# Self-attention: scores one slot ahead, transposed scores in two banks, one bank for the products with values, and loads of later stages moved into the first steps

**Profile.** How to read it: one execution, slowest core, us unless ns; L and a number is a source line. 1 busy time by engine, 2 the same in 40 slices (tenths; PEclk the granted TensorE clock), 3 DMA queues, 4 the chain that set the end, 5 groups by cost and what they waited for, 6 DMA issues and landing times. The chain is left out here.

```text
span 803.9 us, 24509 instructions
## 1 busy us (share of the span) xinstructions
PE 635.8 (79%) x8579; PEld 553.6 (69%) x8579; DVE 533.4 (66%) x1613; ACT 429.5 (53%) x958; POOL 258.3 (32%) x354
## 2 busy tenths in 40 slices
PE   2187877767749999999999999999751499999930
PEld 1165555545438888888988888888650499999930
DVE  3256656765455777888888889887754367777715
ACT  2155545544326666666666666666420377777720
POOL 2212221221021112333333333332234056767640
PEclk9999999999759999999999999999995699999975
DMA  8656456655124000000000000000004222222109
GB/s 261 171 132 147 106 140 151 150 147 130 31 79 198 9 9 16 19 20 20 20 21 20 20 20 20 14 14 12 12 22 86 48 73 75 74 73 70 52 8 313
DMA packets 81482, 60.36 MB, mean 75 GB/s; under 512 B 47552, under 2 KB 73793, under 8 KB 81168
## 3 DMA queue, kind: packets, MB, share of 16 engines
q1 hardware_dynamic: 70752, 48.10, 22.8%
q0 software_dynamic: 4544, 8.47, 3.4%
q10 hardware_dynamic: 6128, 3.02, 1.4%
HBM read 37.06 MB, written 23.41 MB: 75 GB/s over the span
## 5 line engine op out<-in xcount | busy, mean ns | idle before, releaser
L1168 POOL DMA_INDIRECT results_by_token<-ex_y,ex_dest x78 | 79.1, 1014 | 27.3 <-issue 25.2
L403 DVE TENSOR_REDUCE sa_z<-sa_ps_s 128x8 f32<-128x512 f32 x64 | 44.3, 691 | 62.4 <-PE sa_ps_s L494 60.3
L1279 PE MATMUL ex_o<-ex_w_now,ex_hT 128*128 128x128 f32 x624 | 75.7, 275 | 0.0
L1279 PEld LDWEIGHTS ex_o<-ex_w_now,ex_hT 128*128 128x128 f32 x624 | 72.8, 192 | 0.0
L827 DVE TENSOR_REDUCE ca_neg_max<-ca_st 128x8 f32<-128x512 f32 x64 | 43.3, 676 | 43.8 <-PE ca_st L1043 25.6
L712 POOL DMA_INDIRECT rows_by_expert<-ro_rows,ro_place_u x64 | 63.3, 989 | 22.4 <-issue 21.7
L1081 PE MATMUL ca_m<-ca_wo,ca_oT 128*128 128x128 f32 x512 | 63.8, 279 | 2.1 <-DVE ro_logits L915 2.1
L1192 ACT ACTIVATE ex_hT<-ex_h,ex_b_now 128x256 f32<-128x256 f32 x156 | 61.4, 473 | 4.0 <-PE ex_h L1268 3.5
L1268 PE MATMUL ex_h<-ex_xT_hi,ex_w_now 128*128 128x256 f32 x312 | 62.1, 297 | 1.3 <-DVE ex_xT_lo L1240 1.3
L756 ACT COPY ca_q<-ca_p 128x512 f32<-128x512 f32 x64 | 37.6, 588 | 47.6 <-PE ca_p L982 47.5
L1081 PEld LDWEIGHTS ca_m<-ca_wo,ca_oT 128*128 128x128 f32 x512 | 61.1, 195 | 2.4 <-issue 2.4
(11 more groups left out here) (198 smaller groups left out, 1812.8 us busy)
## 6 DMA issues: line engine op xcount, KB each, us to landing
sa_q_scratch<-sa_q_parts SPq DMA_DIRECT2D x64, 96.0 KB
sa_q_st<-sa_q_scratch SPq DMA_DIRECT2D x16, 384.0 KB, 3.8
sa_k_st<-sa_k_scratch SPq DMA_DIRECT2D x16, 384.0 KB, 4.6
ex_rows<-rows_by_expert SPq DMA_DIRECT2D x39, 130.0 KB, 2.3
w<-in_ff_w SPq DMA_DIRECT2D x2, 2048.0 KB, 10.1
co_both<-results_by_token SPq DMA_DIRECT2D x8, 512.0 KB, 7.8
ca_keys<-in_ctxT SPq DMA_DIRECT2D x16, 128.0 KB, 2.2
out_x<-x_sb ACTq DMA_DIRECT2D x8, 256.0 KB, 6.5
```

What stands on the lines that cost most here:

```text
L403: nc.vector.tensor_reduce(z[:, b % 2, :, MAX_ROW:MAX_ROW + G1], ps_s[b % 2][:, :].rearrange("p (a g k) -> p a g k", a=2, g=G1), axis=AX.X, ...
L1168: nc.gpsimd.indirect_dma_start(result_dram, at, y[:, q, h, :], None, bounds_check=TOPK * BATCH * SEQ - 1, oob_is_err=False)\
L1279: ins = nc.tensor.matmul(ps_o[q][:, h * P:(h + 1) * P], hT[:, q, c, h * P:(h + 1) * P], w2_now[:, (slot - 1) % SLOTS, c, :], start=(c == 0 ...
```

**Starting point.**

| what | before |
|---|---|
| time, median of 3 (lowest to highest) | 804.07 us (802.36 to 806.75) |
| the profiled execution's own time; its span | 805.75 us; 803.9 us |
| mean granted clock of TensorE | 0.931 of full speed |
| self-attention: first scores; last residual done | 38.2 us; 229.0 us |
| parts of the first step's q and k ready in SBUF | 16.3 us |
| issue of the fifteen later loads (2.7 MB in all) | 7.9 to 19.5 us |
| busy in 120 to 140 us: PE, DVE, ACT, of 20 us | 14.65, 14.02, 10.35 us |
| DMA share and rate, 12 to 20 us; 120 to 140 us | 1.04, 351 GB/s; 0.62, 153 GB/s |
| issue to landing of the k placement, median | 4.6 us |

**Reference program.**

```python
x = x + self_attention(layernorm(x))           # 16 query heads, 4 key heads of width 8, ALiBi bias
x = x + cross_attention(ctx, layernorm(x), ctx)   # 16 heads of 64, causal mask
x = x + experts(layernorm(x))                  # top 2 of 8 experts, hidden 512

# self_attention, of which each group of 4 query heads shares a key head
q, k, v = x @ Wq, x @ Wk, x @ Wv               # split into heads
a = softmax(q @ k.T * 8 ** -0.5 + slope * (pos_k - pos_q))
return (a @ v) @ Wo
```

**Modification.** The zeroing of the k scratch is issued ahead of the rest of x, and the fifteen loads of later stages are issued five at a time at the end of steps 0, 1 and 2. TensorE waits at first for three loads and not for nine. In the queue, the four writes of the output come before the eight writes of q and k parts, and for a step one later; the read that brings the output back comes after the eight. Scores are made one slot ahead (those of a step's first sequence in the last slot of the step before). The transposed scores alternate between two banks, and the products with values of all steps share one bank, with the product and the sums in different slots. Projections, their low parts, reciprocals, normalising, output product and residual move by one or a few slots.

```diff
@@ -135,8 +135,8 @@
     ps_t = pb("ps_t")
     ps_proj = pb("ps_proj")
     ps_s = [pb("ps_s0"), pb("ps_s1")]
-    ps_z, ps_st = pb("ps_z"), pb("ps_st")
-    ps_pv = [pb("ps_pv0"), pb("ps_pv1")]
+    ps_z, ps_pv = pb("ps_z"), pb("ps_pv")
+    ps_st = [pb("ps_st0"), pb("ps_st1")]
     s_wload = sem("sa_weights_loaded")
     s_prep = sem("sa_weights_split")
@@ -179,35 +179,31 @@
...
-    LOADS, LATER = 7, 15
+    LOADS, LATER = 6, 15
...
         def _(sp):
-            for dst, src in ((wq_raw[:, :], w["sa_wq"]), (wk_raw[:, :], w["sa_wk"])):
+            for dst, src in ((wq_raw[:, :], w["sa_wq"]), (wk_raw[:, :], w["sa_wk"]), (ident[:, :], w["ident"])):
                 sp.dma_start(dst, src).then_inc(s_qk, 16)
-            for dst, src in ((ident[:, :], w["ident"]), (z[:, :, :, :], w["sa_z"]),
-                             (q_rows[MAX_ROW:P, :], w["sa_q_rows"][MAX_ROW:P, :]),
-                             (k_rows[MAX_ROW:P, :], w["sa_k_rows"][MAX_ROW:P, :]), (wv[:, :], w["sa_wv"]),
-                             (ones_gd[:, :, :], w["sa_ones"]), (wo[:, :], w["sa_wo"])):
+            for dst, src in ((q_rows[MAX_ROW:P, :], w["sa_q_rows"][MAX_ROW:P, :]),
...
+                             (wv[:, :], w["sa_wv"]), (ones_gd[:, :, :], w["sa_ones"]), (wo[:, :], w["sa_wo"])):
                 sp.dma_start(dst, src).then_inc(s_wload, 16)
-            rest = slice(TPS * X_PARTS[-1], TILES)
-            sp.dma_start(x_sb[:, rest, :], x_dram[:, rest, :]).then_inc(x_loaded[-1], 16)
-            for dst, src in ((wqT[:, :, :], w["ca_wqT"]), (wkT[:, :, :], w["ca_wkT"]), (wv_raw[:, :], w["ca_wv"]),
-                             (mask_raw[:, :], w["ca_mask"]),
-                             (later.wo[:, :, :], w["ca_wo"]), (later.wg[:, :], w["ff_wg"]),
...
-                             (later.pad[:, :, :], w["ff_pad"])):
-                sp.dma_start(dst, src).then_inc(s_later, 16)
-
             sp.wait_ge(s_zero, 4)
             sp.dma_start(k_dram.rearrange("x r a b g k -> (r a) x (b g k)"), zeros[0:MAX_ROW, :].unsqueeze(1).broadcast_to([MAX_ROW, 2, G1 * TOK]))\
               .then_inc(s_kzero, 16)
+            rest = slice(TPS * X_PARTS[-1], TILES)
+            sp.dma_start(x_sb[:, rest, :], x_dram[:, rest, :]).then_inc(x_loaded[-1], 16)
             sp.wait_ge(s_kzero, 16)
+            of_later = ((wqT[:, :, :], w["ca_wqT"]), (wkT[:, :, :], w["ca_wkT"]), (wv_raw[:, :], w["ca_wv"]),
+                        (mask_raw[:, :], w["ca_mask"]), (later.wo[:, :, :], w["ca_wo"]), (later.wg[:, :], w["ff_wg"]),
...
+                        (later.pad[:, :, :], w["ff_pad"]))
...
@@ -215,32 +211,38 @@
...
                     wait(sp, s_ST, STEP * s)
                     wait(sp, s_written[1 - par], written(s + 1, 1 - par))
-                    for st, dram in ((q_st, q_dram), (k_st, k_dram)):
-                        sp.dma_start(st[0:MAX_ROW, 1 - par, :, :, :].rearrange("r b h q -> r (b h q)").bitcast(FP32),
-                                     dram[1 - par, :, :, :, :, :].rearrange("r a b h q -> (r a) (b h q)"))\
-                          .then_inc(s_placed[1 - par], 16)
+                    sp.dma_start(q_st[0:MAX_ROW, 1 - par, :, :, :].rearrange("r b h q -> r (b h q)").bitcast(FP32),
...
+                    sp.dma_start(k_st[0:MAX_ROW, 1 - par, :, :, :].rearrange("r b g k -> r (b g k)").bitcast(FP32),
...
+                if live(s - 2, STEPS):
+                    wait(sp, s_att, s - 1)
+
+                    for b in range(STEP):
+                        sp.dma_start(by_batch[par][:, :, b, :], att[32 * b:32 * b + 32, par, :, :])\
+                          .then_inc(s_out[par], 16)
                 if live(s + 2, STEPS):
                     wait(sp, s_lo, 2 * (s + 3))
                     if live(s, STEPS):
                         wait(sp, s_placed[par], placed(s, par))
-                    for n, (parts, dram, size) in enumerate(((q_parts, q_dram, 32), (k_parts, k_dram, HD1))):
-                        for h in range(HG):
...
-                if live(s - 1, STEPS):
-                    wait(sp, s_att, s)
-
-                    for b in range(STEP):
-                        sp.dma_start(by_batch[1 - par][:, :, b, :], att[32 * b:32 * b + 32, 1 - par, :, :])\
-                          .then_inc(s_out[1 - par], 16)
-                    wait(sp, s_out[1 - par], STEP * moved(s - 1, 1 - par))
-                    sp.dma_start(attT[:, 1 - par, :], by_head[1 - par]).then_inc(s_move[1 - par], 16)
...
-            pipeline(sp, -2, STEPS + 1, body)
+                    for h in range(HG):
+                        sp.dma_start(q_dram[par, :, :, :, h, :].rearrange("r a b q -> r (a b) q"),
+                                     q_parts[32 * h:32 * h + 32, par, :, :].rearrange("r a (b q) -> r (a b) q", b=STEP).bitcast(FP32))\
...
+                    for g in range(G1):
+                        rows = slice(HD1 * g, HD1 * g + HD1)
+                        sp.dma_start(k_dram[par, rows, :, :, g, :].rearrange("r a b k -> r (a b) k"),
+                                     k_parts[rows, par, :, :].rearrange("r a (b k) -> r (a b) k", b=STEP).bitcast(FP32))\
...
+                if live(s - 2, STEPS):
+                    wait(sp, s_out[par], STEP * moved(s - 2, par))
+                    sp.dma_start(attT[:, par, :], by_head[par]).then_inc(s_move[par], 16)
+                if isinstance(s, int) and 0 <= s < 3:
+                    for dst, src in of_later[5 * s:5 * s + 5]:
+                        sp.dma_start(dst, src).then_inc(s_later, 16)
+
+            pipeline(sp, -2, STEPS + 2, body, 2, 4)
...
@@ -306,17 +308,17 @@
...
+                    nc.scalar.activation(probs[:, owner, (b - 2) % STEP, :, :].rearrange("p g n -> p (g n)"), ps_st[b % 2][:, :],
...
-                if b == 1 and live(s + 2, STEPS):
+                    nc.scalar.copy(q_st[MAX_ROW:P, buf, (b - 1) % STEP, :, :].rearrange("p h q -> p (h q)"), ps_z[MAX_ROW:P, 0:256])\
+                      .then_inc(s_rows, 1)
+                if b == 0 and live(s + 2, STEPS):
                     high_parts(s, par)
-                if b == 1 and live(s + 1, STEPS):
+                if b == 2 and live(s + 1, STEPS):
...
@@ -404,53 +406,61 @@
...
-                maxima()
...
-                if b == 1 and live(s + 2, STEPS):
-                    low_parts()
...
+                def reciprocals(half, step):
+                    if live(step, STEPS):
+                        wait(dve, s_PV, step + 1)
+                        if half == 0:
+                            wait(dve, s_att, step)
+                        cols = slice(P * half, P * half + P)
+                        nc.vector.reciprocal(recip[:, cols], ps_pv[:, 256:512][:, cols]).then_inc(s_rec, 1)
...
+                if b == 1 and live(s - 2, STEPS):
+                    wait(dve, s_rec, 2 * (s - 1))
+                    nc.vector.tensor_tensor(att[:, par, :, :].rearrange("p h q -> p (h q)"), ps_pv[:, 0:256],
+                                            recip[:, :], ALU.mult).then_inc(s_att, 1)
+                if b == 1:
+                    residual()
...
-                if b in (2, 3) and live(s - 1, STEPS):
-
-                    wait(dve, s_PV, s)
-                    if b == 2:
-                        wait(dve, s_att, s - 1)
-                    cols = slice(P * (b - 2), P * (b - 1))
-                    nc.vector.reciprocal(recip[:, cols], ps_pv[1 - par][:, 256:512][:, cols]).then_inc(s_rec, 1)
-                if b == 3 and live(s - 1, STEPS):
-
-                    wait(dve, s_rec, 2 * s)
-                    nc.vector.tensor_tensor(att[:, 1 - par, :, :].rearrange("p h q -> p (h q)"), ps_pv[1 - par][:, 0:256],
-                                            recip[:, :], ALU.mult).then_inc(s_att, 1)
+                maxima()
+                if b == 0:
+                    reciprocals(1, s - 2)
+                if b == 0 and live(s + 3, STEPS):
...
+                if b == 2 and live(s + 2, STEPS):
+                    low_parts()
+                if b == 3:
+                    reciprocals(0, s - 1)
...
@@ -477,58 +487,59 @@
...
-                if isinstance(s, int) and s == -2 and b == 0:
+                if isinstance(s, int) and s == -3 and b == 3:
                     pe.wait_ge(s_split, 9)
-                if isinstance(s, int) and s == 0 and b == 0:
+                if isinstance(s, int) and s == -1 and b == 1:
+                    pe.wait_ge(s_wload, 16 * LOADS)
+                if isinstance(s, int) and s == -1 and b == 3:
                     pe.wait_ge(s_prep, 2)
                     pe.wait_ge(s_rest, 2)
                 n = STEP * s + b
                 prev = par if b else 1 - par
-                if live(n, BATCH):
-
-                    wait(pe, s_placed[par], placed(s, par))
-                    wait(pe, s_reset, s - 1)
-                    wait(pe, s_max, n - 1)
-                    for a in range(2):
-                        ins = nc.tensor.matmul(ps_s[b % 2][:, a * 256:(a + 1) * 256],
```

(130 more changed lines are left out.)

42 lines of the change are left out of this document (13 added, 29 removed).

**Outcome.** The kernel now needs 7.8% more time.

The changed kernel takes 865.35 us (865.08 to 867.28, 4 runs) beside 803.22 us before (798.11 to 806.75, 4 runs): a ratio of 1.0784, 95% interval 1.0722 to 1.0846. The profiled execution has a span of 863.6 us against 803.9, so 59.7 us more. They fall into two parts, one in self-attention and one behind it.

What follows compares the result with a forecast made beforehand. The prediction took self-attention's steps to be bound by SyncE's queue, not an arithmetic engine. From 804 us it took 4 for the start, 6 for the steps and 1 for the last two: about 793 us, 8 times in 10 between 784 and 802.

Steps and rivals of the forecast that it cites:

- the queue's round: SyncE's queue in self-attention: gap of 2.0 us becomes 1.7, round about 10.3 us, 0.4 less, 5 to 6 us over 14 steps.
- the sum: Whole kernel: 804 us less 4 at the start, 6 in the steps and 1 in the last two steps, about 793 us.
- The way to the slower side that was named: Self-attention steps: scores want the placement 2.4 us sooner, each step grows by up to 1 us, 809 us; chance of slower 0.08.
- First scores near 27 us: Start of self-attention: with earlier zeroing, first scores come near 27 us and not 38.2, 11 us less.
- the later loads: Steps 0 to 2: loads hold up a placement about 6 us in step 0, 1 us for the rest; net 4 us less.
- the tail: Last two steps of self-attention, with an idle queue: two banks and the slot ahead are worth 1 us.

**Why the prediction was wrong: a closed loop through the turned read, and a loop of another stage moved in TensorE's program.**

The main cause, in two halves: of the 59.7 us by which the profiled execution became longer (62 us between the medians), 27.9 are self-attention, where a loop of one step makes each step 14.1 us long and not 11.2 (34.8 us, of which 6.9 are won elsewhere), and 31.8 are reloads of TensorE's program in the cross-attention, which start when its loop lies six instructions earlier. The forecast was 793 us (784 to 802); measured were 865.35 us.

**The step that failed in self-attention.** The prediction added up the queue's round: the output's wait to land goes, the placement waits for the last writes, 0.4 us less a step. It asked what the placement waits for and what the queue waits for, but not who waits for the turned read, which the change puts behind the eight writes. It is the output product, and the change puts that into the first slot of a step, ahead of the transposed scores; the residual waits for it on VectorE, ahead of the low parts. In the trace the lap reads: output product at 127.55 us, low parts of q and k done at 133.66 (they come two slots behind it), eight writes issued by 139.15, turned read at 139.20, landed and used at 141.51: 14.0 us. TensorE waited 24.5 us for it in the seven steps between 100 and 200 us, and 2.5 us before. TensorE's mean granted clock fell from 0.95 to 0.82 in this stretch, but only 0.87 us of the lap are its work; the rest is 5.24 us of VectorE, 5.54 of the queue and 2.31 for the turned read. The new order of the queue did what the sum said on the queue; the price came from a consumer that the sum left out.

- With the output product moved to the last slot of the step, its residual behind it, so that the turned read has three slots more, and the program's place restored, the kernel took 799.08 us (ratio 0.9932, interval 0.9903 to 0.9962, to 804.72 us before), with placements 10.78 us apart.
- With the low parts made a slot earlier, placements came 11.95 us apart and self-attention ended 26.2 us sooner than in the changed kernel.
- With the new place of the output in the queue alone put into the kernel before, the time was 851.96 us, placements 15.0 us apart. That is dearer than the whole change in self-attention, where the low parts and the output product lie otherwise.
- With the turned read put ahead of the eight writes, the time was 859.11 us, only 6 us less than the changed kernel. The loop was gone (2.8 us of waits in 100 to 200 us), but the queue stood 3.1 us a round for output writes that now land behind the placement, and came to 13.5 us by itself; TensorE waited 23.8 us for placements. So the output writes directly behind the placement are cheap only when nothing waits for them soon.

**The way to the slower side that was named** was that the placement, wanted a slot sooner, sets the step, for 809 us. It didn't: TensorE's scores waited 10.3 us for placements between 100 and 200 us before, and not once after. Only when the loop was taken away did they wait again, 12.4 us with the output product later and 23.8 us with the turned read early. One half of it did show: the placement can't start before the last transposed scores, and the queue waited 22.5 us for them. But that was because they stood behind the output product, and not because the scores wanted the placement sooner.

**What held.** First scores near 27 us: measured 27.7 us. Of about 11 us won there, the later loads were to give back 7 and leave 4: of 10.5 us at the first scores 5.8 were left at the fourth placement, and the placement behind the big loads took 9.8 us to land where 4.6 is the median, for a hold-up forecast at 6. The round of the queue 0.4 us shorter: 10.78 against 11.19 us once the loop was gone. With it self-attention ended 10.0 us sooner (219.4 against 229.3 us), where the sum had 11: 5.1 up to the fourth placement (4 forecast), 4.9 in the twelve rounds behind it (6), and nothing in the tail (1). These terms were about right and were swamped. The 10.0 is from one trace each, which can be 5 us off; between the medians that kernel gained 5.6 us. The 0.4 was in part luck: the terms that the prediction names add up to 10.3 us for the round before and to 10.0 for the one after, 0.3 less, while the round before was 11.19 us on average.

**The step that wasn't there at all: the rest of the program.** The prediction took the other stages as fixed. From the end of self-attention to the end of the span they took 574.6 us before and 606.4 after, with the same instructions. What differed is that TensorE's program in front of the cross-attention loop has 3248 instructions and not 3254. With twelve waits already met added there, which take six places, the changed kernel took 832.06 us, and the page's instruction packets fell from 71 to 35. With eleven waits less in the kernel before, six places the other way, it took 831.86 us beside 801.28 us, and the packets rose from 35 to 71. The two numbers match in both directions, so the place of the loop brings this half on, without the new self-attention. The gaps come in pairs of 2 to 3.4 us, at each of the four returns to the head of the loop, with nine packets from one return to the next. They add up to 22.0 us; behind three of the pairs the granted clock was down to 0.50 to 0.53 for stretches of 5 us (0.64 behind the first), where it was 1.00 before, and TensorE was busy 10.1 us longer with the same products.

The Trainium skill, "Runtime: NRT & Kernel Launch", section "Instruction fetch mechanics", says that an engine holds its instructions in a store (128 KiB on TensorE) that is refilled in blocks of 16 KiB (256 instructions), that crossing into the next block is mostly hidden, and that a taken branch to a block outside the present window must wait for it to be fetched. The trace agrees with the size of a block (0.57 MB in 35 packets is 16 KB each), with the crossing (35 packets and no such gap in the kernel before) and with the branch: the gaps stand right behind the return of a loop. The page gives no price for it; here four returns cost 32 us.

**What stays open.** Which places are good and which are bad: two were run. With the low parts a slot earlier the loop lay at the bad place, and yet there were three pairs of gaps and 62 packets (27 more than 35, again nine for each pair), 10.6 us less; so the place isn't all that decides, and what else does wasn't found. VectorE's normalising (below) is 1.7 us longer in the lap than it was before; how much of the step that is wasn't tried by itself. It was as long in the kernel with the output product later, with placements 10.78 us apart, so without the loop it doesn't make the steps long.

**What to carry to other kernels.**

When a transfer is moved back in an in-order queue, look for its consumer before adding up the queue: follow the lap consumer, what it lets go, the transfers ahead in the queue, and the transfer again; if it closes within one step, its length is the step. Give the consumer a place late in the step before moving the transfer (a buffer more might do as well; it wasn't tried). And when instructions are added or taken away ahead of a long hardware loop, compare the time of the untouched stages and the number of instruction packets first. If such a stage changed, put the loop back with a few waits already met before anything is concluded about the change.

**What the runs showed of the hardware that had not been expected.**

- Six instructions more or less in front of a loop of TensorE with 756 products a turn switch about 32 us on or off, over four returns to the loop's head, nine instruction packets each: 832.06 us instead of 865.35, and 831.86 instead of 801.28. About two thirds are gaps (22.0 us), most of the rest products slowed by the lower granted clock behind them.
- VectorE's normalising of two tiles took 2.33 us in every step of the changed kernel from 58 to 204 us, and 0.59 us before. GpSimd's write of zeros ran at the same time:

```profile
130.77 1.89 POOL L281 TENSOR_TENSOR sa_q_st<-sa_zeros 4x1024 fp32r<-4x1024 f32 x1
```

  In the kernel before that write ran from 129.06 to 130.95 us, before the normalising at 131.21. It lies in the lap that set the step, ahead of the low parts. The Trainium skill, "SBUF — State Buffer", section "SBUF: two separate sides", says that the two engines share a pair of ports, which the instruction that gets it holds to its end, and that only some instructions of VectorE need it. The trace agrees: the normalising ended at 133.01 us, just behind GpSimd at 132.66. That it is such an instruction isn't shown otherwise.
- Four output writes of 128 KB in all had mostly landed 1.2 us after their issue ended when they were issued behind other writes, and 3.1 us after it when they were issued behind the placement of 768 KB.
